# Stacked score operands by way of device memory, steps moved into the turn before, and PSUM banks shared out 3, 1 and 4 in a four-layer graph network kernel

**Profiler page.** One profiled execution on the slowest core, in us unless ns is written; L12 is line 12 of the kernel. 1 busy time (PEld: TensorE's weight loads), 2 busy tenths in 40 slices (PEclk: granted clock), 3 DMA queues, 4 the chain that ended last, 5 costly groups with the idle time before them and its releaser, 6 DMA issues.

```text
span 3274.0 us, 48101 instructions
## 1 busy us (share of the span) xinstructions
PE 2679.2 (82%) x15179; PEld 2000.2 (61%) x15300; DVE 1875.1 (57%) x5359; ACT 1365.2 (42%) x2633; POOL 690.7 (21%) x554
## 2 busy tenths in 40 slices
PE   1577898989889798879989888978979898897757
PEld 1465667675666667566766657666766757674433
DVE  4445656565666666566666656666565656564332
ACT  1233454534444453544445453444445344442322
POOL 0213122221212221221212222121222223120110
PEclk9889999999999898999989998999989999997867
DMA  3000101111010101101010110101010110101010
GB/s 117 1 7 7 37 17 34 26 28 27 14 41 20 37 17 34 27 13 41 14 37 17 34 27 23 31 15 37 17 41 19 34 27 8 39 14 30 18 35 17
DMA packets 73391, 88.31 MB, mean 27 GB/s; under 512 B 15616, under 2 KB 47360, under 8 KB 73088
## 3 DMA queue, kind: packets, MB, share of 16 engines
q1 hardware_dynamic: 73088, 84.60, 9.7%
HBM read 25.30 MB, written 8.39 MB: 10 GB/s over the span
## 4 chain that ended last, share of the span: by engine, by line
issue 49%; PE 24%; POOL 13%; DVE 7%; ACT 3%; SPq 1%; DMA 1%; POOLq 0%; DVEq 0%; another core or an unknown queue 0%; ACTq 0%
PE a_bank L815 8%; POOL xp L552 5%; PE c_bank L420 3%; PE a_bank L420 2%; PE c_bank L1030 2%; POOL bp L578 1%; POOL bp L557 1%; POOL o_x L573 1%; POOL y_x L589 1%; PE c_bank L951 1%; POOL b_norm_t L545 1%; PE c_bank L1008 1%; POOL o_x L563 1%; SPq L504 1%; ACT b_tile L681 1%
## 5 line engine op out<-in xcount | busy, mean ns | idle before, releaser
L815 PE MATMUL a_bank<-whx,xp 128*128 128x259 f32 x2048 | 537.5, 409 | 61.9 <-DVE wh L1230 28.1
L1325 DVE CUSTOM_DVE_ANT_0 c_bank<-mask_n,c_bank 128x512 f32<-128x512 bf16 x512 | 352.1, 698 | 409.5 <-PE c_bank L951 406.8
L552 POOL TENSOR_TENSOR xp<-xp,mask_t 128x512 f32<-128x512 f32 x256 | 293.2, 1162 | 1320.9 <-DVE xp L1207 1320.9
L815 PEld LDWEIGHTS a_bank<-whx,xp 128*128 128x128 f32 x2048 | 401.8, 203 | 153.8 <-DVE wh L1230 32.9
L734 ACT ACTIVATE yp<-c_bank 128x512 f32<-128x512 f32 x512 | 298.1, 594 | 399.8 <-PE c_bank L967 204.6
L951 PE MATMUL c_bank<-ks,qs 96*128 96x512 f32 x512 | 267.6, 541 | 117.8 <-DMA ks<-qk_part 103.1
L420 PE MATMUL a_bank<-wo_hi,a_fr 128*128 128x258 f32 x1024 | 253.2, 327 | 47.7 <-DVE a_fr L1168 42.1
L965 PE MATMUL c_bank<-qs,ks 98*128 98x512 f32 x512 | 254.4, 508 | 30.2 <-DMA qs<-negm 11.9
L981 PE MATMUL c_bank<-yp,ones 128*32 128x512 f32 x1024 | 260.8, 607 | 4.7 <-issue 4.7
L982 PE MATMUL c_bank<-yp,y_v 128*32 128x512 f32 x1024 | 260.9, 607 | 0.0
L951 PEld LDWEIGHTS c_bank<-ks,qs 96*128 96x128 f32 x512 | 101.1, 206 | 236.4 <-DMA ks<-qk_part 84.7
(11 more groups left out here) (215 smaller groups left out, 5441.9 us busy)
## 6 DMA issues: line engine op xcount, KB each, us to landing
qs<-qk_part SPq DMA_DIRECT2D x384, 64.0 KB, 2.0
ks<-qk_part SPq DMA_DIRECT2D x384, 64.0 KB, 2.0
x_in<-in_x_dram SPq DMA_DIRECT2D x16, 512.0 KB, 3.8
b_tile<-in_x_dram SPq DMA_DIRECT2D x16, 512.0 KB, 3.8
out_dram<-y_x SPq DMA_DIRECT2D x16, 512.0 KB, 2.9
qs<-negm SPq DMA_DIRECT2D x256, 2.0 KB
whx<-in_w_heads_dram SPq DMA_DIRECT2D x2, 512.0 KB, 4.3
yp<-in_adj_dram SPq DMA_DIRECT2D x1, 1024.0 KB, 8.3
```

The lines of the kernel that those rows point to most:

```text
L552: pool.tensor_tensor(xp[:, n % XRING, :], xp[:, n % XRING, :], mask_t[:, j, :], ALU.add)\
L815: last = pe.matmul(bank_at("a", "pv", h, i)[:, 0:D + 3], t, whx[:, j, h, 0:D + 3], start=(j == 0), stop=(j == NI - 1))
L1325: dve.tensor_tensor_reduce(tile[:, :], mask_n[:, i, :], tile[:, :], 1.0, LOWEST, ALU.add, ALU.max, max_t[:, (h // 2) % 2, (h % 2) * NI + i ...
```

**Old kernel.**

| what | before |
|---|---|
| time, median of 3 runs | 3280.61 us (3278.89 to 3280.94) |
| the profiled execution: its own time | 3275.81 us |
| the profiled execution: its span | 3274.0 us |
| TensorE matmuls busy | 2679.2 us (82%) |
| VectorE / ScalarE / GpSimd busy | 1875.1 / 1365.2 / 690.7 us (57 / 42 / 21%) |
| mean granted TensorE clock | 0.922 |
| moved by DMA | 88.31 MB |
| transfers qk_part to qs and ks, each 64.0 KB, 2.0 us from issue to landing | 384 + 384 |
| transfers negm to qs, each 2.0 KB | 256 |

**Computes.**

```python
def reference(x, adj, ...):          # x [16, 512, 256], adj [512, 512], the same for all graphs
    h = relu(layernorm(x)); x = x + L0(h)      # 4 attention heads, elu, an output attention, FFN, layernorm
    h = relu(layernorm(x)); x = x + L1(h)      # one attention head; out and h joined
    h = relu(layernorm(x)); x = x + L2(h)
    h = relu(layernorm(x)); x = x + L3(h)
    return x

def gat(x, W, a):                    # in L0 (slope 0.01) and L1 (slope 0.2)
    Wh = x @ W
    e = leaky_relu(Wh @ a1 + (Wh @ a2).T)
    return softmax(where(adj > 0, e, -1e9)) @ Wh

def L2(h):                           # 8 heads of 32 features
    q, k, v = heads(h @ Wq.T + bq), heads(h @ Wk.T + bk), heads(h @ Wv.T + bv)
    s = where(adj == 0, -inf, q @ k.T / sqrt(32))
    return join(softmax(s) @ v) @ Wo.T + bo

def L3(x):
    return deg * (x @ Wi.T + b) + adj @ (x @ Wj.T)
```

**Change tried.** The high and low parts of the queries and keys of four heads are first written to a tensor in device memory, three transfers each of 256 KB, and read back from there for a pair of heads at a time, one transfer of 384 KB for the queries and one for the keys. The rows of maxima go two heads at a time. The first AHEAD steps of a chain on an engine are moved into the turn before, so that they run for the next graph while the current turn ends; the table RUNS is new throughout. The banks are shared out 3, 1 and 4: all of chain b's results go through one bank, and chain c rotates through three and collects in the fourth. In chain b the broadcast row that is copied to SBUF now comes first of the two, and each elu step stands right behind its exponential.

```diff
@@ b_steps
-        s += [("pe", "pv", (i,)), ("dve", "recip", (i,)), ("act", "elu_exp", (i,))]
-        if i:
-            s += [("dve", "elu", (i - 1,))]
-    s += [("dve", "elu", (NI - 1,))]
+        s += [("pe", "pv", (i,)), ("dve", "recip", (i,)), ("act", "elu_exp", (i,)), ("dve", "elu", (i,))]
@@ c_steps
-            out += [("pe", "qk", (g, t)), ("act", "qk_hi", (g, t)), ("dve", "qk_lo", (g, t))]
+            out += [("pe", "qk", (g, t)), ("act", "qk_hi", (g, t)), ("dve", "qk_lo", (g, t)), ("sp", "part", (g, t))]
-    def stack(h):
-        return [("sp", "stack", (h, 0)), ("sp", "stack", (h, 1))]
+    def stack(p):
+        return [("sp", "stack", (p, 0)), ("sp", "stack", (p, 1))]
-    s += qk(0) + stack(0) + stack(1) + stack(2) + stack(3)
+    s += qk(0) + stack(0) + stack(1)
-                s += stack(2 * p + 2) + stack(2 * p + 3)
+                s += stack(p + 1)
@@ order
+AHEAD = {
+    "pe": {"a": 2, "b": 2, "c": 5},
+    "dve": {"a": 3, "b": 5, "c": 5},
+    "act": {"a": 0, "b": 1, "c": 3},
+    "pool": {"a": 0, "b": 0, "c": 1},
+    "sp": {"a": 1, "b": 0, "c": 14},
+}
 RUNS = {
-    "sp": [0, 0, 9, 1, 0, 11, 0, 1, 1],
...
+    "sp": [0, 0, 1, 0, 1, 8, 1, 0, 8],
 }
 def engine_order(chains, engine):
-    left = {c: [(c,) + step for step in steps if step[0] == engine] for c, steps in chains.items()}
+    left = {c: [] for c in chains}
+    for c, steps in chains.items():
+        own, n = [step for step in steps if step[0] == engine], AHEAD[engine][c]
+        left[c] = [(c, 0) + step for step in own[n:]] + [(c, 1) + step for step in own[:n]]
...
-    return order + left["c"] + left["b"] + left["a"]
+    return order + sorted(left["c"] + left["b"] + left["a"], key=lambda step: step[1])
@@ banks
-        BANKS = {"a": 3, "b": 2, "c": 3}
+        BANKS = {"a": 3, "b": 1, "c": 4}
+        parted = nc.dram_tensor("parted", [NG, 2, G, 3, DH, N], F32, kind="Internal").ap()
-                return [(0, (step, "arow")), (1, (step, "brow"))]
-            return [(None, (step,) + args)]
+                return [(0, (step, "brow")), (0, (step, "arow"))]
+            return [(0, (step,) + args)]
-                return [(2, ("far_out", args[0]))] if args[1] == 0 else []
+                return [(3, ("far_out", args[0]))] if args[1] == 0 else []
-        ROTATE = {"a": 2, "b": 2, "c": 2}
+        ROTATE = {"a": 2, "b": 1, "c": 3}
@@ turns
-                for chain, e, step, args in order:
-                    graph = turn - LAG[chain]
-                    ahead = graph + 1 if step.startswith("next_") else graph
-                    if not isinstance(turn, int) or 0 <= graph and ahead < B:
-                        steps[chain + "_" + step](ahead, *args)
+                for chain, ahead, e, step, args in order:
+                    graph = turn - LAG[chain] + ahead
+                    loaded = graph + 1 if step.startswith("next_") else graph
+                    if not isinstance(turn, int) or 0 <= graph and loaded < B:
+                        steps[chain + "_" + step](loaded, *args)
@@ SyncE
-            def c_stack(b, h, t):
-                g, at = h // G, slice(DH * (h % G), DH * (h % G) + DH)
-                if h >= QRING and t == 0:
-                    sp.wait_ge(*after("c_far_prob", b, far_tile(h - QRING, NI - 1) + 1))
-                    sp.sem_inc(s_slot, 1)
-                ring, parts = ((qs, (0, 0, 1)), (ks, (2, 3, 2)))[t]
-                sp.wait_ge(*after("c_qk_lo", b, 2 * g + t + 1))
-                for r, part in enumerate(parts):
-                    sp.dma_start(ring[r * DH:(r + 1) * DH, h % QRING, :].bitcast(F32),
-                                 qk_part[at, part, :].bitcast(F32)).then_inc(s_stack[h % QRING], 16)
+            def c_part(b, g, t):
+                sp.wait_ge(*after("c_qk_lo", b, 2 * g + t + 1))
+                for r, part in enumerate(((0, 0, 1), (2, 3, 2))[t]):
+                    sp.dma_start(parted[g, t, :, r, :, :], qk_part[:, part, :].bitcast(F32))\
+                        .then_inc(S[("c_q_parted", "c_k_parted")[t]], 16)
+            def c_stack(b, p, t):
+                if t == 0 and p >= 2:
+                    sp.wait_ge(*after("c_far_prob", b, far_tile(2 * p - 3, NI - 1) + 1))
+                    sp.sem_inc(s_slot, 1)
+                g, h = p // 2, 2 * (p % 2)
+                sp.wait_ge(*after(("c_q_parted", "c_k_parted")[t], b, 48 * (g + 1)))
+                sp.dma_start((qs, ks)[t][0:3 * DH, h:h + 2, :].bitcast(F32),
+                             parted[g, t, h:h + 2].rearrange("h r d n -> (r d) h n")).then_inc(s_stack[p % 2], 16)
@@ TensorE, b_rows and b_l1_rows alike
+                pe.wait_ge(*emptied("b", b, "rows", "brow"))
+                pe.wait_ge(*after("b_small", b, 6))
+                broadcast("b", lambda i: BT["b"][:, i, 0:1], ("rows", "brow"))
                 pe.wait_ge(*emptied("b", b, "rows", "arow"))
-                pe.wait_ge(*after("b_small", b, 6))
                 broadcast("b", lambda i: BT["a"][:, i, 0:1], ("rows", "arow"))
-                pe.wait_ge(*emptied("b", b, "rows", "brow"))
-                broadcast("b", lambda i: BT["b"][:, i, 0:1], ("rows", "brow"))
```

More of the change, by code:

```diff
@@ L172, in c_steps @@
     return s + [("sp", "store", ())]
-RUNS = {
[6 rows of a table removed]
-    "dve": [1, 0, 1, 1, 1, 1, 0, 1, 0, 2, 1, 2, 0, 3, 8, 1, 0, 2, 1, 0, 1, 0, 1, 1, 0, 1, 1, 0, 1, 2, 1, 0, 2,
[4 rows of a table removed]
-    "act": [2, 0, 1, 1, 1, 2, 3, 1, 1, 0, 2, 2, 1, 0, 1, 3, 1, 0, 5, 0, 1, 1, 2, 0, 2, 0, 1, 1, 0, 6, 0, 1, 0,
[3 rows of a table removed]
-    "pool": [1, 0, 2, 0, 4, 0, 8, 1, 0, 2, 2, 0, 2, 2, 0, 4, 0, 1, 0, 5],
+AHEAD = {
[5 more added lines that the diff above has]
+}
+RUNS = {
[5 rows of a table added]
+    "dve": [1, 1, 1, 1, 0, 2, 1, 0, 1, 0, 1, 5, 0, 1, 0, 1, 0, 3, 1, 0, 1, 1, 0, 1, 0, 1, 1, 0, 1, 0, 3, 0, 2,
[3 rows of a table added]
+    "act": [1, 0, 1, 2, 1, 1, 0, 1, 0, 4, 0, 1, 6, 0, 1, 1, 2, 0, 3, 1, 0, 2, 0, 4, 0, 1, 0, 1, 0, 3, 5, 0, 2,
[3 rows of a table added]
+    "pool": [1, 1, 1, 0, 3, 0, 9, 1, 0, 3, 3, 0, 2, 1, 0, 2, 5, 2],
+    "sp": [0, 0, 1, 0, 1, 8, 1, 0, 8],
 }
 def engine_order(chains, engine):
-    left = {c: [(c,) + step for step in steps if step[0] == engine] for c, steps in chains.items()}
+    left = {c: [] for c in chains}
+    for c, steps in chains.items():
+        own, n = [step for step in steps if step[0] == engine], AHEAD[engine][c]
+        left[c] = [(c, 0) + step for step in own[n:]] + [(c, 1) + step for step in own[:n]]
     order = []
@@ L316, in gnn_stack_kernel @@
             c_qk_hi=2 * NG, c_qk_lo=2 * NG, c_v=2, c_near_max=HEADS2 * NI, c_max_hi=PAIRS, c_max_lo=PAIRS,
-            c_max_row=64 * PAIRS, c_far_prob=HEADS2 * NI, c_far_out=PAIRS, c_frecip=2 * NG, c_recip_wide=NG,
+            c_max_row=32 * PAIRS, c_q_parted=48 * NG, c_k_parted=48 * NG, c_far_prob=HEADS2 * NI, c_far_out=PAIRS, c_frecip=2 * NG, c_recip_wide=NG,
             c_ctx=NG, c_o=2, c_mj_sum=2, c_mj_hi=2, c_mj_lo=2, c_mi=NI, c_out=2, c_stored=16)
@@ L320, in gnn_stack_kernel @@
         full_sem = {c: [sem(f"{c}_bank{i}_full") for i in range(n)] for c, n in BANKS.items()}
-        s_stack = [sem(f"c_stack_slot{i}_filled") for i in range(QRING)]
-        STACKED = 6 * 16
+        s_stack = [sem(f"c_stack_slots{i}_filled") for i in range(QRING // 2)]
+        STACKED = 2 * 16
         def after(name, b, n):
@@ L327, in after, with stacked @@
             return (s_init, 1) if isinstance(v, int) and v <= 0 else (S[name], v)
-        def stacked(b, h):
-            return s_stack[h % QRING], b * (HEADS2 // QRING * STACKED) + (h // QRING + 1) * STACKED
+        def stacked(b, p):
+            return s_stack[p % 2], b * (PAIRS // 2 * STACKED) + (p // 2 + 1) * STACKED
         def a_bank_of(step, args):
@@ L425, in gnn_stack_kernel @@
         block = ctx.enter_context(nc.Block())
-        FIRST, LAST = LAG["c"] + 1, B - 1
+        EARLY = max(ahead["a"] for ahead in AHEAD.values()) > 0
+        FIRST, LAST = LAG["c"] + 1, B - 1 - EARLY
         def turns(engine, steps, name):
@@ L433, in run @@
             def run(turn):
-                for chain, e, step, args in order:
-                    graph = turn - LAG[chain]
-                    ahead = graph + 1 if step.startswith("next_") else graph
-                    if not isinstance(turn, int) or 0 <= graph and ahead < B:
-                        steps[chain + "_" + step](ahead, *args)
-            for t in range(FIRST):
+                for chain, ahead, e, step, args in order:
[3 more added lines that the diff above has]
+                        steps[chain + "_" + step](loaded, *args)
+            for t in range(-1 if EARLY else 0, FIRST):
                 run(t)
@@ L509, in c_max_rows @@
                     sp.wait_ge(*after(name, b, p + 1))
[L510 to L513, removed]
+                    at = 2 * (p % 2)
+                    sp.dma_start(qs[3 * DH + r:3 * DH + r + 1, at:at + 2, :].rearrange("p k (i n) -> p (k i) n", i=NI)
```

(22 more changed lines are left out.)

**Predicted.** TensorE was taken to bound the kernel between its ends, busy 174.24 of 200 us in a steady stretch. The terms summed as 3280.6 - 75 - 25 - 30 - 10 + 40 = 3181 us, range 3090 to 3300 us.

**Effect.** The edit cost 4.3% of the run time.

| what | before | after |
|---|---|---|
| time, median | 3279.75 us | 3422.3 us (3415.26 to 3428.35) |
| ratio to before, 95% interval | | 1.0434 (1.0411 to 1.0456) |
| span of the profiled execution | 3274.0 us | 3417.4 us |
| mean granted TensorE clock | 0.922 | 0.899 |
| TensorE matmuls busy | 2679.2 us (82%) | 2709.8 us (79%) |

The change makes the kernel 4.3% slower, where 3% faster was forecast. The page of the kernel after: first the chain that ended last, by engine and by line, then the DMA issues (KB each, us from issue to landing).

The account below looks back on a forecast made before the run.

Parts of the forecast that it names:

- The stack: Stacked query and key rows: twelve transfers per pair of heads become two, gaining 2 us per graph, 30 us.
- That idle time is paid again in slow matmuls: TensorE's aggregating matmuls run slower after a long gap, so each such gap costs 1.6 us or more again.
- Moving the next graph's first steps into the turn before: Head of each graph: earlier VectorE statistics and TensorE transposes hide most of the input wait, 5 us x 15 = 75 us.
- The 25 us that the clock was to give: TensorE's clock: hiding the input wait at graph heads was to gain 25 us more.
- The single bank of chain b: Middle chain: each of 22 fillings waits for the emptying before, costing 2.5 us per graph, 40 us.
- the fourth bank of chain c: Last layers: score tiles run further ahead, gaining some 10 us, mostly in the drain.
- The strongest counter-case of the prediction: Middle chain's single-bank hand-offs delay ready matmuls, 0.7 us per filling, 246 us, giving about 3387 us; slower had 0.25.

**Why the prediction was wrong.**

**The main cause.** The writes of the stacked rows to device memory are slow because of the shape of their destination. Its outermost dimension is 4, the heads of a group; while they run the DMA engines are busy to a share of 0.26 and move 101 GB/s. TensorE waits 297.4 us for the stacked rows instead of 103.1 us. With the tensor laid out so that a write has 128 rows outermost, and the order and the banks of the change kept, the wait is 28.7 us and the kernel takes 3089.9 us, against 3422.3 us as changed and 3279.3 us before. This layout alone turns 4.3% slower into 5.8% faster. The Trainium skill, page "DMA: Bandwidth & Descriptors", section "Why a DMA increments its semaphore by 16 and not by 1", says that a transfer is split over the largest number of engines, up to 16, that divides the slowest dimension of both sides. By that rule a write with 4 outermost and 128 rows at the source uses four, and the trace agrees: 0.257 of sixteen engines, at the same speed per busy engine as with the spread layout (379 and 377 GB/s, scaled to all sixteen).

**The stack was taken to gain 30 us.** This is the step that failed, and it decides the sign. The prediction counted transfers (twelve become two), saw that a write and a read now come in a row, and took the earlier start of chain c to hide them; it gave the writes no duration. But six writes stand in front of the read of the keys, 1.57 MB at about 102 GB/s, 15.4 us, and the first score matmul needs the keys. At the head of one graph the read of the keys is issued 19.9 us after the first write, and TensorE stands still for 11.0 us; with spread writes that distance is 9.6 us and the standstill 0.3 us. With the old copies inside SBUF in the new order the kernel took 3221.5 us, so the path as written costs 201 us; put into the old order by itself it costs 426 us (3705.6 against 3279.3 us).

**That idle time is paid again in slow matmuls was right**, but it ran the other way. In steady turns the granted clock fell from 0.94 to 0.91 and TensorE's busy time for a turn rose:

| a steady turn, us | before | changed | changed, writes spread | changed, copies inside SBUF |
|---|---|---|---|---|
| length | 187.6 | 197.8 | 177.7 | 186.1 |
| TensorE waits for stacked rows | 6.1 | 15.6 | 0.6 | 7.4 |
| TensorE busy | 162.4 | 166.6 | 162.9 | 164.2 |
| granted clock | 0.94 | 0.91 | 0.95 | 0.94 |

Between the changed kernel and the one with spread writes a turn differs by 20.1 us: 15.0 us of the wait and 3.7 us of slower matmuls, by these rows.

**Moving the next graph's first steps into the turn before was taken to hide 75 us of the wait for the input.** The wait at the input's transposes did fall, from 132.9 to 46.9 us, 86 us. But the transposes of y_h, the normalised input of chain c's layers, now wait as well. TensorE's wait for them over the whole span, before and after:

```profile
PE c_bank L772 <- ACT y_h L703: 21.1, 7, 8.5
```

```profile
PE c_bank L787 <- ACT y_h L719: 98.6, 21, 6.5
```

It is the same 98.6 us with spread writes and with the old copies, so it belongs to the new order and not to the transfers. The move brings chain c's first transposes to the end of TensorE's turn, which is the likely reason; no run takes that move back alone. So the wait named was hidden as foretold, and 77.5 of the 86 us came back as a wait that the sum did not hold. The paired maxima rows, which the sum left out, added another: TensorE waited 30.4 us for them, 11.9 us before. The 25 us that the clock was to give did not show: with the old copies inside SBUF a steady turn had the same clock, 0.94, and TensorE was busy 164.2 us of it, 162.4 us before.

**The single bank of chain b was taken to cost 40 us, and the fourth bank of chain c to gain 10 us.** In the change's order the share of 1 and 4 is worth 253 us against 2 and 3 (3085.7 and 3338.8 us, with the same ScalarE order and spread writes). With two rotating banks TensorE waited for chain c's: 89.7 us behind exponentials and 53.9 us behind row maxima, where with three it was 0.2 and 0.5 us. In front of all fillings of chain b it waited 50.5 us with the single bank and 22.6 us with two. By these waits the single bank costs about 28 us, near the 40 us foretold, and the term that was mis-sized is the fourth bank of chain c. The strongest counter-case of the prediction, 246 us lost at the single bank's hand-offs, did not happen either. A part of the 253 us belongs to the order, which was made for these banks.

**The total.** The order, the early steps, the banks and the paired maxima rows together gained 57.8 us with the old copies (3221.5 us, 0.9806 to 0.9843 of before), and the path with its slow writes took 201 us: together the 143 us measured. For all but the stack the prediction had summed to 70 us gained. That this is near 57.8 us is luck: a steady turn became only 1.5 us shorter (187.6 to 186.1 us), 14.6 us in ten turns of the 53.7 us between the two profiled spans. The rest was won in the first and last turns, where the prediction had put little.

**What to carry to other kernels.**

Read a transfer's outermost dimension on both sides before counting transfers or bytes: a busy share of the DMA engines that stayed at 0.26 while a wait hung on them was here the sign of a transfer that did not spread, and a permuted layout of a scratch tensor can mend it without touching anything else. When a step is moved ahead to hide a wait, look for the wait that its new neighbours get. Judge PSUM bank shares together with the order of steps: the same order with another share lost 8%.

**What was not expected of the hardware.**

- The round trip over device memory with spread writes beat twelve copies inside SBUF for a pair: 3089.9 against 3221.5 us in the same order. A write of 256 KB landed in 2.6 us and a read of 384 KB in 3.9 us, while each 64 KB copy inside SBUF took 2.0 us and their issues came about 0.6 us apart on one queue.
- A high granted clock did not mean a fast kernel: with banks 2 and 3 the steady clock was 0.97 and a turn 194.2 us, with 1 and 4 it was 0.95 and 177.7 us. In ten such turns with banks 2 and 3 TensorE waited 72 times for exponentials and 52 times for maxima, none of them longer than 1.7 us, and the clock stayed up; the 11.0 us standstill of the changed kernel took it to 0.50.
